# Causal attention's bf16 score matmuls: 53 zero rows placed between the feature rows and the rows of negated maxima

## What was changed

GpSimd sets partitions 64 to 127 of `ka` and `qa` to zero, one memset for each of the four groups and each tile (eight in all), ahead of its other constants but two. The ones and the negated maxima move from rows 72 to 74 to rows 125 to 127. The fills contract over rows 0 to 124 and the scores over all 128 rows; rows 72 to 124 are zero on both sides, so the sums are the same. SyncE issues the ones rows only after the eight memsets.

```diff
 ROWS = 9 * DK
+TAIL = P - 3
...
                 sp.wait_ge(pool_zero, 5)
+                sp.wait_ge(G.padded, 2 * NG)
                 for g in range(NG):
-                    sp.dma_start(G.ka[ROWS:ROWS + 3, g, :, :], ones_row[:, :, :]).then_inc(G.ones_in, 16)
+                    sp.dma_start(G.ka[TAIL:P, g, :, :], ones_row[:, :, :]).then_inc(G.ones_in, 16)
...
+                pool.wait_ge(const_done, 2)
+                for g in range(NG):
+                    for tile in (G.ka, G.qa):
+                        pool.memset(tile[64:P, g, :, :].rearrange("p h t -> p (h t)").bitcast(F32), 0.0).then_inc(G.padded, 1)
+                pool.wait_ge(G.padded, 2 * NG)
                 for k in range(2):
                     pool.memset(G.va_g[k][:, :, :, :], 0.0).then_inc(pool_zero, 1)
...
-                        sp.dma_start(qa[ROWS + a:ROWS + a + 1, g, :, :].rearrange("o h (t c) -> o (h t) c", c=P),
+                        sp.dma_start(qa[TAIL + a:TAIL + a + 1, g, :, :].rearrange("o h (t c) -> o (h t) c", c=P),
                                      neg_t[32 * a:32 * a + 32, :]).then_inc(neg_in, 16)
...
-                            mm = pe.matmul(bank[:, nk * h:nk * (h + 1)], qa[0:ROWS, g, h0 + h, chunk(i, P)],
-                                           ka[0:ROWS, g, h0 + h, k0:k0 + nk], start=True, stop=True, skip_group_check=True)
+                            mm = pe.matmul(bank[:, nk * h:nk * (h + 1)], qa[0:TAIL, g, h0 + h, chunk(i, P)],
+                                           ka[0:TAIL, g, h0 + h, k0:k0 + nk], start=True, stop=True, skip_group_check=True)
...
-                        mm = pe.matmul(score_bank[u % 2][:, k, 0:n], ka[0:ROWS + 3, g, 2 * p + k, chunk(j, P)],
-                                       qa[0:ROWS + 3, g, 2 * p + k, q0:q0 + n], start=True, stop=True)
+                        mm = pe.matmul(score_bank[u % 2][:, k, 0:n], ka[:, g, 2 * p + k, chunk(j, P)],
+                                       qa[:, g, 2 * p + k, q0:q0 + n], start=True, stop=True)
```

More of the change, by code:

```diff
@@ L2212, in build @@
             G.v_pad, G.ones_in = mem.sem("v_pad"), mem.sem("ones_in")
-            G.qk_in = mem.sem("qk_in")
+            G.qk_in, G.padded = mem.sem("qk_in"), mem.sem("padded")
             stage_front(nc, G, A)
```

## What the kernel has to compute

```python
x = L0_attn_x                                   # (2, 1024, 128)
h = _layernorm(x) * (1 + ca) + sa
Q, K, V = (_split_heads(h @ W.T, 16) for W in (WQ, WK, WV))
scores = jnp.einsum('bhqd,bhkd->bhqk', Q, K) / jnp.sqrt(dk)     # dk = 8
scores = jnp.where(causal, scores, NEG)
m = jnp.max(scores, axis=-1, keepdims=True)
e = jnp.exp(scores - m)
out = jnp.einsum('bhqk,bhkd->bhqd', e / jnp.sum(e, axis=-1, keepdims=True), V)
x = x + ga * (merge_heads(out) @ WO.T)
...                                             # mixture of 64 experts, then a 4-layer RWKV block and a second mixture
```

## The kernel as it stood

| | us |
|---|---|
| three timed executions | 590.94, 590.08, 621.96 |
| median | 590.94 |
| profiled execution | 594.44 |
| its slowest core (0), span | 592.7 |
| its other cores, spans | 574.1 to 589.9 |
| core 0: TensorE, VectorE, ScalarE, GpSimd busy | 526.3, 406.9, 335.2, 177.4 |
| mean granted TensorE clock, core 0 | 0.922 of full |
| the same, cores 1 to 7 | 0.939 to 0.953 |

### One profiled run, no edit

How to read it: one execution, slowest core, us unless ns; L and a number is a source line. 1 busy time by engine, 2 the same in 40 slices (tenths; PEclk the granted TensorE clock), 3 DMA queues, 4 the chain that set the end, 5 groups by cost and what they waited for, 6 DMA issues and landing times. The chain is left out here.

```text
span 592.7 us, 8058 instructions; the slowest of 8 cores (574.1 to 592.7 us)
## 1 busy us (share of the span) xinstructions
PE 526.3 (89%) x2630; PEld 345.9 (58%) x2630; DVE 406.9 (69%) x789; ACT 335.2 (57%) x630; POOL 177.4 (30%) x215
## 2 busy tenths in 40 slices
PE   7978999999877798879778999969999999998987
PEld 5734633333322145558456788748766866766975
DVE  2766597656862517968798877667877877877725
ACT  3302153445647858635456455567779778877453
POOL 5001102142351428542665566571211301000000
PEclk9867697559989969979999999999999999999999
DMA  4243061000200136039754320030001003000000
GB/s 116 90 136 82 24 152 52 9 11 3 69 15 2 62 112 226 1 89 232 267 173 133 123 91 1 1 116 19 0 6 54 1 4 91 0 1 0 2 2 9
DMA packets 27925, 38.15 MB, mean 64 GB/s; under 512 B 6466, under 2 KB 17840, under 8 KB 27440
## 3 DMA queue, kind: packets, MB, share of 16 engines
q1 hardware_dynamic: 27148, 36.59, 21.4%
q10 hardware_dynamic: 736, 1.05, 0.6%
HBM read 33.85 MB, written 2.49 MB: 61 GB/s over the span
## 5 line engine op out<-in xcount | busy, mean ns | idle before, releaser
L917 ACT ACTIVATE pt<-psum 128x1024 f32<-128x1024 f32 (+3 forms) x96 | 76.3, 811 | 104.7 <-PE psum L779 103.9
L1024 DVE TENSOR_REDUCE part_max<-psum 128x1 f32<-128x512 f32 (+3 forms) x152 | 91.8, 658 | 35.7 <-PE psum L762 27.6
L759 PE MATMUL psum<-ka,qa 72*128 72x512 bf16 (+3 forms) x192 | 68.3, 411 | 5.7 <-DMA ka<-rows_k 4.4
L708 POOL TENSOR_SCALAR_AFFINE_SELECT pt<-pt 128x256 f32<-128x256 f32 x64 | 25.9, 408 | 131.8 <-ACT pt L917 131.3
L976 ACT ACTIVATE va_g<-psum 128x512 f32<-128x512 f32 x66 | 39.5, 598 | 38.1 <-PE psum L856 35.8
L854 PE MATMUL psum<-h_hi,moe_hi 128*128 128x512 f32 x132 | 54.4, 412 | 2.9 <-ACT va_g L976 2.9
L779 PE MATMUL psum<-qa,ka 75*128 75x512 bf16 (+3 forms) x192 | 54.3, 377 | 2.9 <-DMA qa<-neg_t 1.9
L796 PE MATMUL psum<-pt,va_g 128*32 128x512 f32 (+3 forms) x384 | 50.9, 612 | 3.0 <-POOL pt L708 3.0
L127 PE MATMUL psum<-ident,centre 128*128 128x128 f32 x362 | 49.7, 297 | 4.0 <-DVE identb L292 4.0
L855 PE MATMUL psum<-h_hi,moe_lo 128*128 128x512 f32 x132 | 52.9, 401 | 0.0
L856 PE MATMUL psum<-h_lo,moe_hi 128*128 128x512 f32 x132 | 52.1, 395 | 0.0
(11 more groups left out here) (308 smaller groups left out, 1116.5 us busy)
## 6 DMA issues: line engine op xcount, KB each, us to landing
qa<-comb_rows SPq DMA_DIRECT2D x32, 256.0 KB, 4.9
ka<-comb_rows SPq DMA_DIRECT2D x32, 256.0 KB, 4.7
moe_raw<-in_moe_w SPq DMA_DIRECT2D x33, 192.0 KB, 3.6
wt_c<-in_channel_w SPq DMA_DIRECT2D x4, 512.0 KB, 3.7
qa<-rows_q SPq DMA_DIRECT2D x9, 192.0 KB
ka<-rows_k SPq DMA_DIRECT2D x9, 192.0 KB
part_od<-acc SPq DMA_DIRECT2D x16, 64.0 KB, 2.1
wmod<-in_L_wmod ACTq DMA_DIRECT2D x2, 384.0 KB, 7.8
```

What stands on the lines that cost most here:

```text
L759: mm = pe.matmul(bank[:, nk * h:nk * (h + 1)], qa[0:ROWS, g, h0 + h, chunk(i, P)], ka[0:ROWS, g, h0 + h, k0:k0 + nk], start=True, stop=Tru ...
L917: act.activation(pt[:, u % 4, :, 0:n], score_bank[u % 2][:, :, 0:n], ACT.Exp, scale=SCALE)\
L1024: dve.tensor_reduce(part_max[:, h0:h0 + heads, slot], bank_of("fill", f)[:, 0:heads * nk].rearrange("p (h n) -> p h n", h=heads), AX_X, AL ...
```

## Timing with the edit

New time over old: 0.9965, so close to no change.

The changed kernel takes 589.28 us against 591.71 us for the kernel before, medians of 20 executions each. The ratio is 0.9965, with a 95% interval of 0.9951 to 0.998: faster by 0.35%, some 2 us, where 10 us were forecast. The profiled execution's slowest core has a span of 587.6 us (578.1 to 587.6 over the cores), its mean granted clocks are 0.956 to 0.970. Ratios and intervals leave out executions in which the cores of one die ran at a lower clock than the others, so they can differ a little from the ratio of the medians.

A forecast was written before the change was run, and what follows sets the result against it. The prediction took TensorE to bound the attention wherever its clock is at half. From 591 us it took 13 for the clock and added 3 for the memsets: 581 us, range 570 to 593.

The forecast's parts named there:

- The claim that the clock depends on the rows in use: In the attention, TensorE's clock looks at how much of the array works; 125 and 128 rows bring it back sooner.
- The amount of half clock: In the attention, core 1 has 40 us at half clock, worth 21 us; a bit over half, 13 us, goes.
- The price of a microsecond at half clock: In the attention, each us at half clock loses 0.53 us, a rate from core 0's long stretch; 13 us gained.
- The cost of the memsets: Before the first fill, eight memsets, 14.6 us in all, move the first store by 2, perhaps 4 us; 3 summed.
- The choice of the core that sets the time: Kernel's end: cores with attention like core 1's, up to 589.9 us, set the new time, not core 0.

## Looking back

### Why the prediction was wrong: the clock's price, not its direction

**The main cause of the small gain.** The change has two effects that partly cancel. Matmuls over 125 and 128 rows bring TensorE's clock back sooner (0.79 over 30 to 60 us, 0.67 before), which ends the attention about 5 us earlier, not the 13 us forecast: with the zeros written where they do not delay the front stage, the attention's last matmul stood at 191.0 us against 196.0 in the kernel before. The eight memsets ahead of the front stage's other constants take 3 us of that back: in the changed kernel it stood at 194.1 us. What is left, 2 us, is the 591.71 to 589.28 us measured.

**The claim that the clock depends on the rows in use held.** The prediction took it that the clock looks at how much of the array works; the runs show what the rows do to it. The fills are the matmuls whose scores VectorE reduces to row maxima; the score matmuls feed the exponential. With the same memsets and the same late start, but fills over 72 rows and scores over 75, the mean granted clock of 30 to 60 us was 0.64, near the 0.67 before the change; over 125 and 128 rows it was 0.79. With only the fills put back to 72 rows, the clock was 0.67 again in that stretch, where the fills come first, and kept its rise where only scores run (150 to 200 us, 0.94 against 0.84 before). In what way the clock comes to follow the rows, no run shows. TensorE's being busy isn't enough: in the kernel before, core 0 had this window, with fills over 72 of 128 rows and scores over 75 (busy time of matmuls first, clock third from the end):

```profile
97.70:135.20 37.50, 37.50 (x165) 13.02 (x165) 20.96 (x34) 13.98 (x19) 10.73 (x20) 0.50 0.03 9
```

Matmuls busy for 37.50 of 37.50 us, at 0.50: this is the stretch that the prediction put at some 40 us; from 60 to 70 us the same core had another 10.00 of 10.00 us at 0.50. It was TensorE that did not stand idle; VectorE was busy 20.96 us of it. More than 10 us at half between 60 and 150 us came on 4 of 24 cores in the three traces with 72 and 75 rows and on none of 40 in the five where the scores span 128. Busy time alone does not account for the clock in these traces, and neither do the rows alone: cores 1 to 7 of the kernel before stood at 1.00 from 60 to 150 us over the same rows.

**The amount of half clock was about right.** The prediction counted 40 us at half on a core like core 1 and took away a bit over half, 24 or 25 us by its rate. The traces show 38 us before, on the mean of the seven cores without a long slow stretch, and 19 after: 19 taken away. That some of it follows idle waits and stays, as the prediction had it, shows on core 6 of the changed kernel: its lowered stretches between 34 and 200 us begin at 34.4, 44.6, 153.8 and 188.0 us, and ahead of them TensorE was busy 1.18 of 4.40 us (30.0 to 34.4), 1.59 of 3.60 (41.0 to 44.6), 0.67 of 3.80 (150.0 to 153.8) and 0.59 of 3.00 (185.0 to 188.0).

**The price of a microsecond at half clock was the step that failed.** The prediction held that TensorE sets the pace of the attention wherever its clock is at half. It took 0.53 us for each us at half, from core 0's long stretch, and so 13 us. Measured, the attention from first fill to last output matmul went from 162.6 us (cores 1 to 7) to 158.1 us, that is 4.6 us for 19 us of half clock, or 0.24 each. Where both kernels have the memsets, and only the rows differ, it went from 164.8 us (the six cores without a long slow stretch) to 158.1 us, for 23 us of half clock, or 0.29 each. With 4.6 us in place of 13, the prediction's sum would have been 591 - 4.6 + 3 = 589 us.

The rate of 0.53 came from a stretch in which TensorE was busy throughout. It was also read too high: core 0's clock of 60 to 150 us was 0.73 on the mean, which is 48 us at half and not some 40, so the 21.4 us by which its last fill came later than core 1's make 0.45 each. The half clock that the change removes lies elsewhere, where TensorE also waits for others. In the first stretch these are VectorE's maxima and the loads; for the loads of the keys core 6's fills waited 8.2 us before and 11.7 after, three times each. In the kernel before, core 6:

```profile
36.00:39.00 3.00, 3.00 (x13) 1.04 (x12) 3.00 (x7) 0.00 (x0) 0.00 (x0) 0.50 0.48 138
39.00:42.00 3.00, 1.24 (x4) 0.28 (x3) 2.27 (x8) 0.00 (x0) 0.00 (x0) 0.50 0.26 61
```

and in the changed kernel:

```profile
39.00:42.00 3.00, 2.94 (x14) 0.96 (x12) 3.00 (x7) 0.00 (x0) 0.00 (x0) 0.63 0.55 147
42.00:45.00 3.00, 0.81 (x3) 0.22 (x3) 2.57 (x9) 0.00 (x0) 0.00 (x0) 0.94 0.18 50
```

VectorE is busy 3.00 of 3.00 us at either clock (third figure of busy time), and TensorE then waits, 0.81 us busy of 3.00 at 0.94. A faster clock lengthens that wait: between 33 and 60 us core 6's fills waited for VectorE's maxima 8.5 us before, then 10.1 us (total, times, longest):

```profile
PEld psum L759 <- DVE part_max L1024: 8.5, 16, 2.3
...
PEld psum L766 <- DVE part_max L1031: 10.1, 19, 2.3
```

In the last stretch, 145 to 198 us, the score matmuls waited for ScalarE's exponentials, as long before as after:

```profile
PEld psum L779 <- ACT pt L917: 12.2, 17, 1.7
...
PEld psum L786 <- ACT pt L924: 12.5, 17, 1.7
```

Two runs price the first stretch again: with the fills alone over 72 rows, 7.4 us more at half clock cost 1.4 us there; with filler matmuls ahead of the first fill, 4.6 us less brought 0.6 us there and nothing at the attention's end.

**The cost of the memsets was right, and one half of its mechanism too.** 3 us were forecast, by way of the rows of ones that are issued only behind the memsets (1.80 us for each zero memset, as forecast); the first fill moved from 33.1 to 35.8 us, and with the memsets put elsewhere it came back to 33.0. The first store of queries moved by 1.7 us. It is a VectorE operation held up as well as the ones rows issued late: a 128x512 operation on SBUF took 3.04 us beside GpSimd's memset and 0.49 without. The prediction had this only as "perhaps". In the changed kernel the two delays end almost together, the issues at 24.69 us and the store at 24.74; with the memsets but 72 and 75 rows, core 6's ones were issued by 24.45 us and the store left only at 26.50, so there VectorE's delay set it. In the changed kernel the held operation ended 0.28 us behind the memset; what holds it, the trace doesn't show. With 72 and 75 rows the memsets cost more, 0.87% (0.52 to 1.22); the clock was lower there too, and the excess was not separated.

**The choice of the core that sets the time was right.** The prediction had other cores than the late core 0 set the new time. Core 0's attention ended at 215.5 us, 20 us behind the others, but its span was only 3 us over core 6's. Core 6 waited 15.3 us for expert weights and core 0 4.8. With the loads of the experts' factors made small the wait vanished on all cores, so those loads make it; why core 0 was spared most of it is not shown, as core 1, which came with the others, did not wait at all. So the removal of such a stretch, the largest thing that the change does to the clock, was worth 3 us of the 20 here. On the other cores nothing is given back: with the memsets out of the way, 2.8 us earlier at the first fill stayed 2.9 us earlier behind the experts.

**What stays open.** The net gain is 0.35% on the first chip and unresolved on another (1.0013, interval 0.9968 to 1.0058), where pairs of cores had a lower mean clock than the rest, more often in the changed kernel (see the last section). The changed kernel and the one with the memsets out of the way were not timed on one chip.

### What to carry to other kernels

Before a gain of clock is priced, look at the very windows where the clock is low and see which engine is busy all through them; a rate taken from a stretch in which TensorE was busy throughout (0.53) was about twice what the rest was worth (0.24 to 0.29). In this kernel matmuls over 72 and 75 rows ran at half clock for 37.5 us on core 0 although TensorE never idled, and with zero rows up to 125 and 128 the mean clock of 30 to 60 us rose from 0.64 to 0.79; but the memsets for them belong where they delay neither GpSimd's other constants nor VectorE's work in SBUF, which here was worth 3 us of 5.

### What the runs showed of the hardware that was not expected

- A fill's matmul took as long over 125 rows as over 72 (core 6: shortest 216 ns, longest 634 in both, median 378 and 379), but the granted clock differed. Score matmuls of 512 columns started most often 215 ns apart at 1.00 and 427 ns apart at 0.50, over 75 rows as over 128 (all cores): 2.4 and 1.2 columns per ns, where the legend of the windows has 2.4 and 1.2 GHz.
- Two cores that are neighbours (0 and 1 in the kernel before, 4 and 5 with the memsets alone) were spared the wait for weights together when one of them was late: 4.8 and 0 us, 0 and 6.9, where the others waited 9 to 16. Why neighbours were spared together is not shown.
- On another chip than the first, four cores (0, 1, 4, 5) ran their experts at a granted clock of 0.81 while the others had 1.00. Core 0, then core 2, of the changed kernel there:

```profile
320.00:340.00 20.00, 20.00 (x77) 16.61 (x77) 13.00 (x18) 8.85 (x16) 10.04 (x9) 0.81 0.32 110
```

```profile
320.00:340.00 20.00, 20.00 (x88) 16.31 (x87) 15.19 (x20) 10.63 (x20) 12.78 (x10) 1.00 0.39 124
```

  77 matmuls against 88 in the same 20 us. The four are two pairs of neighbours; what sets the 0.81 is not shown. The lower clock blurs the comparison on that chip, and not evenly. Without the two of each kernel over 600 us, all 12 executions of the changed kernel there had at least one pair of neighbours with a lower mean clock than the rest (0.916 to 0.932 against 0.951 and more), and 7 of the 15 of the kernel before (0.895 to 0.910). Among those with such a pair the medians are 593.9 and 596.0 us, a ratio of 0.9965, as on the first chip; the 8 of the kernel before without one have 589.8. This split was made after the fact. Whether the change brings such pairs about is open: on the first chip no execution of the changed kernel under 600 us had one.
- The same split bears on the run with small factor loads: with such a pair 585.2 to 585.8 us against 596.0, without one 579.6 us (a single execution) against 589.8, so some 10 us either way, the lower end of what was expected.
